# Start-up of an attention and feed-forward kernel: warm matmuls in one block, a new order of x's splits, statistics and sums of q

**Profile.** One profiled execution on the slowest core, in us unless ns is written; L12 is line 12 of the kernel. 1 busy time (PEld: TensorE's weight loads), 2 busy tenths in 40 slices (PEclk: granted clock), 3 DMA queues, 4 the chain that ended last, 5 costly groups with the idle time before them and its releaser, 6 DMA issues.

```text
span 288.0 us, 4563 instructions; the slowest of 8 cores (286.5 to 288.0 us)
## 1 busy us (share of the span) xinstructions
PE 276.0 (96%) x1645; PEld 241.5 (84%) x1645; DVE 266.5 (93%) x432; ACT 203.0 (70%) x299; POOL 33.8 (12%) x59
## 2 busy tenths in 40 slices
PE   5899999999999999999999999999999999999891
PEld 4787888888888888888888888888889999899891
DVE  3898999989998999899989998999899999989794
ACT  2386998598889788978897859785758553515560
POOL 2373200020002000200020002000200000302022
PEclk9799999999999999999999999999999999999997
DMA  4870211021102110211021101110000000000011
GB/s 146 216 125 27 70 42 37 1 72 39 36 6 69 36 38 4 73 36 39 7 66 36 40 0 39 39 38 0 0 2 0 2 0 3 0 2 0 2 37 37
DMA packets 16935, 10.53 MB, mean 37 GB/s; under 512 B 4624, under 2 KB 16400, under 8 KB 16912
## 3 DMA queue, kind: packets, MB, share of 16 engines
q1 hardware_dynamic: 16640, 10.24, 14.0%
q10 hardware_dynamic: 272, 0.00, 0.1%
HBM read 6.56 MB, written 0.52 MB: 25 GB/s over the span
## 4 chain that ended last, share of the span: by engine, by line
PE 84%; DVE 9%; POOL 2%; DMA 1%; issue 1%; ACT 1%; POOLq 0%; DVEq 0%; ACTq 0%
PE ps_s L1067 29%; PE ps_out L1091 29%; PE ps_aux L1110 7%; PE ps_aux L1041 7%; PE ps_s L1184 3%; PE ps_aux L1099 2%; DMA x_own<-in_L_attn_x_dram 1%; PE ps_out L1087 1%; PE ps_s L1041 1%; PE ps_aux L1204 1%; DVE stats L812 1%; PE ps_out L1204 1%; POOL rstd L355 1%; DVE h L928 1%; POOL k_rnorms L355 1%
## 5 line engine op out<-in xcount | busy, mean ns | idle before, releaser
L480 ACT ACTIVATE p<-ps_s 128x1024 f32<-128x1024 f32 x60 | 61.7, 1029 | 32.8 <-PE ps_s L1067 32.1
L664 DVE TENSOR_TENSOR p_lo<-p,p_hi 128x1024 fp32r<-128x1024 f32 x60 | 72.8, 1215 | 5.0 <-ACT p_hi L481 4.9
L481 ACT ACTIVATE p_hi<-ps_s 128x1024 fp32r<-128x1024 f32 x60 | 61.6, 1026 | 0.0
L1067 PE MATMUL ps_s<-qT_lo,kT_hi 128*128 128x512 f32 (+1 forms) x152 | 54.8, 360 | 0.0
L1067 PE MATMUL ps_s<-qT_hi,kT_lo 128*128 128x512 f32 (+1 forms) x152 | 54.4, 358 | 0.0
L1067 PE MATMUL ps_s<-qT_hi,kT_hi 128*128 128x512 f32 (+1 forms) x152 | 54.4, 358 | 0.0
L1091 PE MATMUL ps_out<-p_hi,v_lo 128*128 128x512 f32 (+1 forms) x136 | 51.4, 378 | 0.0
L1091 PE MATMUL ps_out<-p_lo,v_hi 128*128 128x512 f32 (+1 forms) x136 | 50.1, 368 | 0.0
L1091 PE MATMUL ps_out<-p_hi,v_hi 128*128 128x512 f32 (+1 forms) x136 | 50.0, 367 | 0.0
L1067 PEld LDWEIGHTS ps_s<-qT_lo,kT_hi 128*128 128x128 f32 x152 | 28.7, 189 | 5.0 <-DVE qT_lo L658 0.3
L1067 PEld LDWEIGHTS ps_s<-qT_hi,kT_hi 128*128 128x128 f32 x152 | 28.6, 188 | 4.4
(11 more groups left out here) (170 smaller groups left out, 568.1 us busy)
## 6 DMA issues: line engine op xcount, KB each, us to landing
qT<-q_turns SPq DMA_DIRECT2D x48, 64.0 KB, 2.1
wq_raw<-in_L_attn_Wq_dram SPq DMA_DIRECT2D x8, 256.0 KB, 4.2
wo_raw<-in_L_attn_Wout_dram SPq DMA_DIRECT2D x8, 256.0 KB, 2.9
x_own<-in_L_attn_x_dram SPq DMA_DIRECT2D x2, 256.0 KB, 4.0
x_other<-in_L_attn_x_dram SPq DMA_DIRECT2D x2, 256.0 KB, 4.5
out_dram<-y SPq DMA_DIRECT2D x4, 128.0 KB, 1.8
wkv_raw<-in_L_attn_Wkv_dram SPq DMA_DIRECT2D x1, 256.0 KB, 5.2
wi_gate<-in_L_ffn_w_gate_dram SPq DMA_DIRECT2D x1, 256.0 KB, 6.3
```

The costliest lines, as they stand in the source:

```text
L480: act.activation(p32[n % NB][:, :], ps_s[n % 2][:, :], ACT.Exp, scale=SCALE)
L481: act.activation(p_hi[n % NB][:, :], ps_s[n % 2][:, :], ACT.Exp, scale=SCALE).then_inc(p_done, 1)
L664: nc.vector.tensor_tensor(p_lo[n % NB][:, :], p32[n % NB][:, :], p_hi[n % NB][:, :], ALU.subtract).then_inc(p_lo_done, 1)
L1067: ins = pe.matmul(ps_s[n % 2][:, j * (W // per):(j + 1) * (W // per)], kT[a][:, (j0 + j) * P:(j0 + j + 1) * P], qT[k % 2][w][:, hd, q], st ...
```

**Starting point.**

- time, median of 3 runs: 289.62 us (289.53 to 289.68)
- the profiled execution: 289.81 us
- span of the slowest core in it (core 3): 288.0 us
- spans of the eight cores: 286.5 to 288.0 us
- TensorE busy, core 3: 276.0 us (96%)
- VectorE busy: 266.5 us (93%)
- ScalarE busy: 203.0 us (70%)
- GpSimd busy: 33.8 us (12%)

**Computes.**

```python
xn = layernorm(x, g_norm)                  # x: (4, 1024, 256)
q = xn @ Wq                                # 16 heads of 128
k, v = split(xn @ Wkv)                     # one head for all
q, k = l2norm(q * 16) * 4, l2norm(k) * 4
o = softmax(q @ k.T) @ v                   # per head
x = layernorm(x + layernorm(o @ Wout, g_out))
x = layernorm(x + swiglu(x, w_gate, w_up, w_down, s_gate, s_up, s_down))
```

**Patch.** The warm-up matmuls ahead of the first transposes go from 11 to 15, and the two between the transposes of group 0 and group 1 are gone. The low half of the first q weights is made by GpSimd in place of VectorE. ScalarE evacuates group 1 of x before it splits the k and v weights. VectorE splits group 1 right behind group 0, takes the statistics of group 2 after that, and the statistics of group 3 between the two sums of squares of q; group 3 is normalized after q's first head. GpSimd's list follows: the reciprocal roots of group 3 stand between those of q's two heads.

```diff
-        AT_START, AT_X = 11, (2, 0)
+        AT_START = 15
...
             for g in range(2):
                 x_rstds(g)
-            for g in range(2, NT // PT):
-                x_rstds(g)
+            wq_split(0)
+            x_rstds(2)
             q_rsqrt(0, 0)
+            x_rstds(3)
             q_rsqrt(0, 1)
             k_rsqrt(0)
             pool.wait_ge(q_normed, 2)
...
             wq_split(0)
             act.wait_ge(g_loaded, 16)
             x_evac(0)
+            x_evac(1)
             act.wait_ge(wkv_loaded, 16)
             act.activation(wkv[0][:, :, :], wkv_raw[:, :, :], ACT.Copy).then_inc(wkv_hi, 1)
-            x_evac(1)
             q_evac(0, ps_s[1])
...
             for g in range(2):
                 x_apply(g)
-            wq_split(0)
             dve.wait_ge(g_loaded, 16)
             x_split(0)
+            x_split(1)
             x_norm(2)
-            x_split(1)
-            x_norm(3)
             dve.wait_ge(wkv_hi, 1)
             nc.vector.tensor_tensor(wkv[1][:, :, :], wkv_raw[:, :, :], wkv[0][:, :, :], ALU.subtract).then_inc(wkv_lo, 1)
             x_apply(2)
             q_norm_sum(0, 0)
-            x_apply(3)
+            x_norm(3)
             q_norm_sum(0, 1)
             q_norm(0, 0)
+            x_apply(3)
             x_split(2)
...
             for g in range(2):
                 x_transpose(g)
-                warm_up(AT_X[g], ps_out[:, 0:OWN], warm)
             q_project(0, ps_s[1])
```

**Estimate beforehand.** VectorE's work list was taken to bound the first 30 us, with TensorE nearly always busy behind it. 289.62 + 0.35 gave about 290.0 us, between 289.2 and 290.8; chance of slower by over 0.2%: 0.40.

**Effect.** Slower: a run takes 0.69% more time than it did.

The changed kernel took 291.73 us (median of 5 runs, 291.30 to 291.95) against 289.62 us before (median of 5, 289.10 to 290.31): a ratio of 1.0069, interval 1.005 to 1.0087, so about 2 us slower. The profiled execution took 291.35 us, with a span of 289.5 us on the slowest core (before: 289.81 and 288.0 us). Four executions of all those told of here, in which the cores of one die ran at a lower granted clock and the program took over 300 us, are left out of every median and ratio.

What follows compares the result with a forecast made beforehand.

Steps and rivals of the forecast that it cites:

- The new order of group 3: Start-up, all cores: VectorE waits for GpSimd's roots; k's norm, transposes and first scores come 0.9 us later on core 0.
- the root of group 3: GpSimd's list: ready about 1 us after q's first root, 0.74 us for the power, the rest for the sum.
- Group 1 split first: Core 0, q's projection: starts when it did, ends at most 0.2 us sooner because group 1 is split earlier.
- The warm matmuls: Core 3, first transposes: full clock, q's projection some 0.5 us sooner, leaving 0.3 to 0.4 us of loss; core 0 unchanged.
- the way to a slower kernel: Clock falls within q's projection, or slowest core gains nothing in front: 0.9 us or more lost, about 290.7 us; no own chance.

**Why the prediction was wrong.**

The forecast was 290.0 us, slightly slower; the kernel took 291.73 us, a ratio of 1.0069. The direction was right and the size was not. The main cause of the loss is two delays of VectorE in the first 20 us, which TensorE, busy nearly all the time afterwards, never makes up. From the first matmul of q's projection to the first exponential (the distance, below) the kernel before needs 14.40 us and the changed one 16.21 us on cores that have both delays; from there to the end both need some 262.6 us. Added to the time before, the 1.81 us give 291.43 us, inside the interval of the measured ratio (291.07 to 292.14 us). With both causes taken out and the rest of the change kept, the distance was 14.26 us and the ratio 1.0004.

**The new order of group 3: right, and about the right size.** The prediction said that moving group 3's statistics between the sums of q takes work out of a gap and makes VectorE wait for GpSimd's root, for 0.9 us. On a core with this delay alone the distance is 15.39 us, 0.99 us over 14.40; with the old order alone put back it fell from 16.21 to 15.19 us, and in kernels whose split of the weights on GpSimd waits for group 1, from 15.39 to 14.26 us. One term in it was too small: the prediction had the root of group 3 ready about 1 us after q's first one, and it came 1.29 us after it (15.70 to 16.99 us), since the power takes 1.05 us beside VectorE's scaling of q and not the 0.74 us that it took before.

**GpSimd's split of the weights: the step that failed.** The prediction put no term on it: neither the 0.69 us of work that VectorE is spared nor what GpSimd's 1.26 us beside VectorE would cost. In the trace after, an instruction of VectorE that normalizes group 1 and takes 0.41 us elsewhere took 1.35 us: it began 0.06 us after GpSimd's 1.26 us split and ended 0.15 us after it. With the split made to wait for that normalization the two instructions that normalize group 1 took 0.73 us again in place of 1.67 us, and the distance fell from 16.20 to 15.39 us. With the old order the same delay is worth 15.19 - 14.25 = 0.94 us. The Trainium skill, page "SBUF — State Buffer", section "Who interferes with whom", has GpSimd and VectorE share one pair of ports as an exclusive lock. Its section "SBUF: two separate sides" says that of a GpSimd instruction and a VectorE instruction in a two-port mode, or one with two inputs in SBUF if GpSimd's reads SBUF, the one that starts first has the pair for its whole instruction. The traces agree in part: VectorE's instruction ends only once GpSimd's has. But 1.20 us left of the other and a whole 0.41 us of its own would be 1.61 us and not 1.35 us, and on two cores VectorE's instruction started first, by 0.08 and 0.09 us, and was held all the same, to 1.49 and 1.50 us. So that the two hold each other up is shown by taking the overlap away; that a lock of ports does it is not shown, nor whether this instruction is of the kind that the page names.

**Group 1 split first: the two parts of the change meet.** The prediction saw only a gain of up to 0.2 us in it (0.14 us was measured with the old order put back and GpSimd's split made to wait). But it also takes away the work that covered a late group 1. In the kernel before with only the weights' split moved to GpSimd, the two instructions took 1.69 us and the distance stayed at 14.41 us, since VectorE took group 2's statistics meanwhile. In the changed kernel it has nothing to do and waits 0.84 us for ScalarE's evacuation.

**The warm matmuls: the mechanism held, the gain did not reach the time.** The forecast was 0.5 us sooner on the slowest core, leaving 0.3 to 0.4 us of loss. Slow transposes (1.05 us or more for four) did go: two of eight cores before, none with 15 warm matmuls. But alone, this part gave 0.9992 (0.9963 to 1.002). On cores where x comes early the longer run of warm matmuls holds the transposes back, to 7.7 us and a projection 6.60 us after the first statistics where the kernel before has 5.7 to 6.2 us. The prediction read one execution, in which the slowest core happened to be one with slow transposes, as if that core always set the time, and set the gain there against the loss. Over all executions on one chip no such gain is left: the median core went from 287.2 to 288.9 us and the slowest core, in the median of the executions, from 288.1 to 289.85 us, 1.7 us and 1.75 us more.

**The clock fell later, on a few cores.** The prediction named this as the way to a slower kernel and put it in q's projection. In the changed kernel's profile one core had it behind the projection, at 20 us, after TensorE had been busy for 2.49 us of 4, and needed 0.56 us more than a neighbour with both delays, which had been busy for 2.48 us of 4 and kept its full clock. The slowest core had a mean granted clock of 0.990 or less in 10 of the changed kernel's 13 executions and in 4 of 17 of the kernel before on one of the two chips. But the slowest core lost hardly more than the median core (1.75 against 1.7 us), so the fallen clock often decides which core is last and adds nothing clear to the difference. It explains none of the 1.8 us that cores at full clock lose too.

**What to carry to other kernels.**

Work given to an idle engine is not free if the engine that gave it away must run beside it: look at what VectorE does in the very microseconds in which GpSimd would work, find in a trace whether those two instructions hold each other up, and if VectorE's is on the path, let GpSimd wait. In a list that an engine works through in order, a piece of work between two steps of a chain may be what hides a wait; before moving it, add up what the engine will then have to wait for. Judge a per-core effect in a program of eight cores by all cores and several executions, not by the one that ended last in one profile.

**What was not expected of the hardware.**

- VectorE's `tensor_scalar` of 128x256 float32 with its two scalars from memory, 0.41 us, does not run beside GpSimd's `tensor_tensor` of 128x512: started 0.06 us later it took 1.35 us, and started 0.08 us earlier it took 1.49 us. VectorE's low half of x, a `scalar_tensor_tensor` with one input in PSUM and one in SBUF, ran beside the same GpSimd instruction on the cores where the weights came late, and kept its 0.48 us.
- GpSimd's power of a few values, 0.7 us, did not hold up the same instructions: the two that normalize group 0 took 0.73 us on core 3 of the changed kernel with GpSimd's roots running beside them. The other way round it was held up: beside VectorE's scaling of q, a `tensor_tensor` of 128x512, the power of 128x2 values took 1.05 us on all eight cores, against 0.70 to 0.77 us elsewhere.
- The same 1.26 us on GpSimd costs 0.8 us or nothing on cores of the same execution, by when the weights' DMA lands: core 0's split began at 8.07 us, core 3's at 7.57 us.
